# A transformer tower of four layers in f32: transposes by TensorE issued as ordinary products with the identity

### What is the reference?

```python
q, k = rope(x @ wq + bq), rope(x @ wk + bk)
probs = jax.nn.softmax(jnp.einsum('bqhd,bkhd->bhqk', q, k) / sqrt(32))   # layer 0 adds a causal mask
out = jnp.einsum('bhqk,bkhd->bqhd', probs, v)
```

```python
h = h + attn0(ln(h)); h = h + ffn0(ln(h))     # softmax attention; base + routed low-rank experts
h = h + attn1(ln(h)); h = h + ffn1(ln(h))     # sigmoid attention; routed low-rank experts
h = h + scan2(ln(h)); h = h + ffn2(ln(h))     # selective scan; base + Fourier branch
h = h + attn3(ln(h)); h = h + ffn3(ln(h))     # softmax attention; base + mixed low-rank experts
```

### What does the change do?

A helper `turn` issues `pe.matmul` with the same stationary operand (the data), the same moving operand (the identity) and the same output as `pe.transpose` had. It takes the place of `pe.transpose` at all seven places. Waits, order and buffers are those of before.

```diff
--- before.py
+++ after.py
@@ -319,6 +319,10 @@
             return mm
 
 
+        def turn(pe, out, x, unit):
+
+            return pe.matmul(out, x, unit, start=True, stop=True)
+
         def gemm3(pe, out, w_of, x_of, kts=KT, first=True, last=True):
 
             for k in range(kts):
@@ -747,7 +751,7 @@
                 else:
                     pe.wait_ge(AC.sem, AC.at(f"pt{g}_{u - 2}", c))
                 for j in range(4):
-                    mm = pe.transpose(PS[0:S, 5 + u % 2, j * S:(j + 1) * S], s_buf[g % SB][:, j, u, :],
+                    mm = turn(pe, PS[0:S, 5 + u % 2, j * S:(j + 1) * S], s_buf[g % SB][:, j, u, :],
                                       const("ident", S)[:, 0:S])
                 mm.then_inc(PE.done(f"P{g}_{u}"), 1)
                 if u > 0:
@@ -968,7 +972,7 @@
                             else:
                                 pe.wait_ge(AC.sem, AC.at(f"pt{2 * b - LAG - 1}_3", c))
                             for k in range(KT):
-                                mm = pe.transpose(PS[0:S, 5 + k // 4, k % 4 * P:k % 4 * P + P],
+                                mm = turn(pe, PS[0:S, 5 + k // 4, k % 4 * P:k % 4 * P + P],
                                                   vT[:, k, b * S:(b + 1) * S], ident)
                             mm.then_inc(PE.done(f"Vt{b}"), 1)
                         if g < GROUPS:
@@ -1179,7 +1183,7 @@
                                 elif what == "comb":
                                     pe.wait_ge(V.sem, V.at("comb", c))
                                     for b in range(CB):
-                                        mm = pe.transpose(PS[0:EXPERTS, 1, b * S:(b + 1) * S], comb[:, b, :],
+                                        mm = turn(pe, PS[0:EXPERTS, 1, b * S:(b + 1) * S], comb[:, b, :],
                                                           const("ident", S)[:, 0:S])
                                     mm.then_inc(PE.done("comb0"), 1)
                                     ln_p1(pe, n)
@@ -1253,7 +1257,7 @@
                 for x in "qkv":
                     pe.wait_ge(V.sem, V.at(f"{x}sum"))
                     for f in range(2):
-                        mm = pe.transpose(PS[:, 1, f * HDH:(f + 1) * HDH], rows[x][:, f * P:(f + 1) * P],
+                        mm = turn(pe, PS[:, 1, f * HDH:(f + 1) * HDH], rows[x][:, f * P:(f + 1) * P],
                                           const("ident", HDH)[:, 0:HDH])
                     mm.then_inc(PE.done(f"{x}t"), 1)
 
@@ -1361,7 +1365,7 @@
                             else:
                                 pe.wait_ge(AC.sem, AC.at(f"vt{b - 2}", c))
                             for k in range(KT):
-                                mm = pe.transpose(PS[0:S, VT_BANK[b] + k // 4, k % 4 * P:k % 4 * P + P],
+                                mm = turn(pe, PS[0:S, VT_BANK[b] + k // 4, k % 4 * P:k % 4 * P + P],
                                                   x[:, k, b * S:(b + 1) * S], ident)
                             mm.then_inc(PE.done(f"Vt{b}"), 1)
                         pe.wait_ge(LA.sem, LA.at("square", n))
@@ -1943,7 +1947,7 @@
                     for b in range(CB):
                         for f in range(2):
                             o = (b % 2) * 256 + f * P
-                            mm = pe.transpose(PS[0:S, 5 + b // 2, o:o + P], vT[:, f, b * S:(b + 1) * S], ident)
+                            mm = turn(pe, PS[0:S, 5 + b // 2, o:o + P], vT[:, f, b * S:(b + 1) * S], ident)
                     mm.then_inc(PE.done("Vt0"), 1)
                     for g in range(GROUPS + LAG):
                         if g < GROUPS:
@@ -2104,7 +2108,7 @@
                                 pe.wait_ge(AC.sem, AC.at("query", c))
                                 mm = pe.matmul(PS[0:CB, 1, 8:8 + EXPERTS], query, keys, start=True, stop=True)
                             elif what == "turn":
-                                mm = pe.transpose(PS[0:EXPERTS, 1, 32:32 + CB], score, const("ident", CB)[:, 0:CB])
+                                mm = turn(pe, PS[0:EXPERTS, 1, 32:32 + CB], score, const("ident", CB)[:, 0:CB])
                             elif what == "mix":
                                 pe.wait_ge(AC.sem, AC.at("turned", c))
                                 for j in range(NJ):
```

### What did one profiled run look like?

The page is one execution under the profiler, slowest core; times in us unless marked ns, Lnnn a source line. Parts: engine busy times, 40 slices in busy tenths (PEclk is TensorE's granted clock), DMA queues, the critical chain, the costliest instruction groups (busy, mean ns, idle before and its releaser), DMA issues. The chain is left out here.

```text
span 5188.1 us, 86777 instructions
## 1 busy us (share of the span) xinstructions
PE 4036.1 (78%) x34338; PEld 3182.7 (61%) x34338; DVE 3360.4 (65%) x3435; ACT 1437.2 (28%) x2628; POOL 1246.1 (24%) x670
## 2 busy tenths in 40 slices
PE   0379888998888978865766676668978888887888
PEld 0267666776666768754444454445767777775666
DVE  8764546545455654466999999995666556664444
ACT  1432223212221113212444444441022222222000
POOL 2321323213230000001555565550012111220000
PEclk9788777887778988777999999989976677667999
DMA  0410000000020000000000000001010000002000
GB/s 24 156 57 26 26 18 10 26 26 26 18 99 17 0 0 0 9 0 37 34 34 33 34 33 34 33 7 64 0 49 2 2 1 2 2 2 78 18 18 26
DMA packets 18205, 140.07 MB, mean 27 GB/s; under 512 B 3772, under 2 KB 4424, under 8 KB 6504
## 3 DMA queue, kind: packets, MB, share of 16 engines
q1 hardware_dynamic: 17896, 135.48, 6.7%
HBM read 109.65 MB, written 24.76 MB: 26 GB/s over the span
## 5 line engine op out<-in xcount | busy, mean ns | idle before, releaser
L325 PE MATMUL banks<-arena 128*128 128x260 bf16 x4864 | 1358.4, 279 | 185.7 <-DVE arena L379 99.5
L326 PE MATMUL banks<-arena 128*128 128x260 bf16 x4864 | 1348.9, 277 | 0.0
L327 PE MATMUL banks<-arena 128*128 128x260 bf16 x4864 | 1348.3, 277 | 0.0
L1559 POOL TENSOR_TENSOR arena<-arena 128x1040 f32<-128x1040 f32 x256 | 629.3, 2458 | 1317.5 <-POOLq L1487 889.6
L1657 PE MATMUL banks<-arena 128*128 128x260 f32 x2048 | 569.2, 427 | 221.4 <-DVE arena L1592 220.6
L325 PEld LDWEIGHTS banks<-arena 128*128 128x128 bf16 x4864 | 476.0, 98 | 292.1 <-issue 156.6
L1657 PEld LDWEIGHTS banks<-arena 128*128 128x128 f32 x2048 | 406.6, 207 | 381.3 <-DVE arena L1592 316.5
L1580 DVE TENSOR_TENSOR_SCAN arena<-banks,arena 128x1040 f32<-128x1040 f32 x256 | 591.7, 2311 | 8.3 <-issue 5.0
L326 PEld LDWEIGHTS banks<-arena 128*128 128x128 bf16 x4864 | 482.8, 99 | 123.8 <-issue 14.5
L1620 ACT ACTIVATE banks<-arena 128x256 f32<-128x256 f32 x1024 | 425.8, 463 | 375.3 <-DVE arena L1580 375.3
L327 PEld LDWEIGHTS banks<-arena 128*128 128x128 bf16 x4864 | 474.9, 98 | 83.1
(11 more groups left out here) (232 smaller groups left out, 5294.7 us busy)
## 6 DMA issues: line engine op xcount, KB each, us to landing
arena<-bc_scratch SPq DMA_DIRECT2D x8, 4160.0 KB, 13.7
arena<-h_scratch SPq DMA_DIRECT2D x16, 1040.0 KB, 4.9
arena<-in_qkv_w SPq DMA_DIRECT2D x12, 1024.0 KB, 4.9
h_scratch<-arena SPq DMA_DIRECT2D x1, 8320.0 KB, 22.4
out_h<-arena SPq DMA_DIRECT2D x8, 1040.0 KB, 3.9
arena<-in_base_w SPq DMA_DIRECT2D x8, 1024.0 KB, 8.0
h_scratch<-arena SPq DMA_DIRECT2D x7, 1040.0 KB, 4.6
arena<-h_scratch SPq DMA_DIRECT2D x1, 7280.0 KB, 21.3
```

The lines of the kernel that those rows point to most:

```text
L325: pe.matmul(out, w_of(k, 0), x_of(k, 0), start=first and k == 0, stop=False)
L326: pe.matmul(out, w_of(k, 0), x_of(k, 1), start=False, stop=False)
L327: mm = pe.matmul(out, w_of(k, 1), x_of(k, 0), start=False, stop=last and k == kts - 1)
L1559: g.tensor_tensor(st[i % ST], ux[:, m, :].unsqueeze(1).broadcast_to([P, UN, CT]), words(BC_AT + slot * BC_W + q * UW, UN, CT), ALU.mult).t ...
```

### How fast was the old version?

| | before |
|---|---|
| time, median of 3 executions (lowest to highest) | 5194.68 us (5191.52 to 5196.03) |
| profiled execution: its time, its span | 5190.13 us, 5188.1 us |
| PE (TensorE products) busy | 4036.1 us (78%), 34338 instructions |
| PEld (TensorE weight loads) busy | 3182.7 us (61%) |
| DVE (VectorE) busy | 3360.4 us (65%) |
| ACT (ScalarE) busy | 1437.2 us (28%) |
| POOL (GpSimd) busy | 1246.1 us (24%) |
| mean granted TensorE clock | 0.833 of full speed |

### What happened to the run time?

Run time went up by 3.9%.

The kernel became slower: 5399.24 us (median of 4 executions, 5392.23 to 5403.7) against 5195.35 us (now the median of 4 executions), a ratio of 1.0388 with a 95% interval of 1.0369 to 1.0407, or about 204 us. The profiled execution has a span of 5401.7 us, and the mean granted clock is 0.83, as before.

What follows compares the result with a forecast made beforehand. TensorE sets layer 3's pace at half clock, VectorE at full. About 90 us return in layer 3, layer 0 stays near even, and some 20 us of losses elsewhere are offset: likeliest 5110 us, range 5010 to 5400 us.

Steps and rivals of the forecast that it cites:

- The other way that it had named: Strongest counter-case: the many small products don't lift the clock, giving 5400 us; slower overall had chance 0.43.
- each turn doubles: Softmax attention, layers 0 and 3: a 65-column transpose of 0.12 us becomes a product of 0.24 us at half clock.
- the loss would be near 200 us if the clock stayed at 0.50: At clock 0.50, probability turns add at most 245 us, value turns some tens more: about 5400 us.
- 245 us at most: Layers 0 and 3 at clock 0.50: 2048 turns of L750 times 0.12 us, nearly all of layer 3's half.
- I expect the clock to move instead: Softmax attention: without transposes, the granted clock leaves 0.50; at full clock turns cost as before, scores and products halve.
- the 90 us that were to come back in layer 3: Layer 3's attention at the full clock: about 1.4 us saved in each of 64 groups, 90 us.
- a layer 0 that was to end near even: Layer 0's attention, with VectorE close behind TensorE, may end with about no net change.
- The gain expected at a full clock: Layer 3: a group falls from 7.08 us to 5.3 us, bound by VectorE.

### Why was the prediction wrong?

The main cause of the slowdown is that an ordinary f32 product is two instructions on TensorE where an f32 transpose is one, each as long as the transpose, in stages that run at a granted clock of 0.50, which the change did not lift, and where TensorE sets the pace (layer 3) or is the busiest engine (layer 0). With every turn issued as two transposes, so without an ordinary product, the kernel took 5387.75 us, 191 us more than before, against 204 us for the ordinary products; the ratios, 1.0363 (1.0345 to 1.0380) and 1.0388 (1.0369 to 1.0407), overlap. The doubled count thus accounts for 191 of the 204 us; whether the 12 us between the two medians are a further cost of ordinary products stays open.

The prediction's likeliest time was 5110 us, because it expected the clock to rise. The other way that it had named, that the many small products do not lift the clock and the time is 5400 us, is what happened (5399.24 us). Point by point, where a group is the scores, the turns and the value products of 16 heads:

- That each turn doubles was right. In layer 3 sixteen records of 65 columns take 2.02 us, (2.02 - 0.32)/15 = 0.11 us each, and each turn has two.
- That the loss would be near 200 us if the clock stayed at 0.50 was right. Its parts were sized less well. The 2048 turns of probabilities were put at 245 us at most, nearly all of layer 3's half, and cost 155 us when they alone were ordinary products (5352.45 us): 105 us in layer 3, 50 us in layer 0. In layer 3 a group grew by 1.52 us and not by 16 x 0.12 = 1.9 us, since an added instruction took 0.11 us and the first eight turns now cover a wait of 0.19 us for ScalarE's copy; in layer 0 TensorE had been idle for 10.18 of 48 us, which can have taken up some of it. By difference, the turns of the values and the few others make up the rest, about 49 us.
- The step that failed is "I expect the clock to move instead". The prediction took it that the transposes keep the clock low, because TensorE was nearly always busy at 0.50 and part of that work was transposes. After the change layer 3 runs 64 us of ordinary products without a gap, 64.00 of 64 us busy, and the granted clock is 0.50 throughout. So neither idle time nor the transposes were what held it. With that step fell the 90 us that were to come back in layer 3 (105 us were lost) and a layer 0 that was to end near even (82 us were lost).
- What let the clock rise shows when only the shape is changed. With the same ordinary turns given 128 rows in place of 65, at the same count and the same 2.02 us per sixteen, the clock of the profiled execution rose to 1.00 in seven of the eight chunks (of 4 images) of layer 3, a group there fell from 8.60 to 5.91 us, and the kernel took 5286.39 us. With transposes of 128 rows and 128 columns the clock rose as well, and the kernel took 5219.93 us. So the shape of the turns made the difference, for the products their rows alone, and not whether they were transposes. They did not ensure it: in the one chunk left (the fourth) of the run with 128-row products the clock stayed at 0.50 for the whole attention, and why is open. How rows and columns weigh against each other, and whether it matters what the added rows hold, was not tried.
- The Trainium skill (TensorE: Matmul & The Clock Gate, Part 4) says that transposes do not count as busy in the same way. The run with 128-row transposes disagrees: 1.00 in a stretch where 65x65 transposes had 0.50. The measurement decides.
- The gain expected at a full clock, a group of layer 3 bound by VectorE near 5.3 us, was nearly the right size: 5.91 and 5.83 us were measured in the two runs that reached it. (The sum had a slip: from 7.08 to 5.3 us is 1.8 us, and 1.4 us a group was counted, without a reason.) It did not hold there, though. At the full clock TensorE waits for VectorE, and after a wait of 2.40 us the clock was back at 0.50.

The lesson in reasoning: rows that would have told were in the trace before. Layer 3's group held 3.8 us of ordinary value products in 7.08 us at 0.50, which made it doubtful that transposes were what kept the clock down:

```profile
4430.22 1.07 PE L739 MATMUL banks<-arena 65*32 65x65 f32 x8 [0.19 <-ACT arena L710]
...
4431.85 1.07 PE L739 MATMUL banks<-arena 65*32 65x65 f32 x8
...
4433.49 1.70 PE L739 MATMUL banks<-arena 65*32 65x65 f32 x16
```

And in layer 1 of the kernel before, the clock falls from 1.00 to 0.50 within a run of ordinary f32 products of 65 rows (L1377), with TensorE busy for all of the time; it is back at 1.00 in the run of 128-row products (L1353, from 2136.27 us). The timeline row, then windows (stretch, length, busy time and count of PE, PEld, DVE, ACT and POOL, granted clock, DMA share, GB/s):

```profile
2122.31 9.15 PE L1377 MATMUL banks<-arena 65*128 65x65 f32 x64
...
2124.00:2128.00 4.00, 4.00 (x35) 4.00 (x35) 3.14 (x6) 0.71 (x2) 0.00 (x0) 0.92 0.00 0
2128.00:2132.00 4.00, 4.00 (x19) 3.90 (x19) 3.96 (x3) 0.00 (x0) 0.00 (x0) 0.50 0.00 0
...
2136.00:2140.00 4.00, 4.00 (x66) 3.89 (x66) 2.32 (x1) 0.00 (x0) 0.00 (x0) 1.00 0.00 0
```

### What carries over to other kernels?

Count the instructions before replacing an f32 transpose by an f32 product: here the product was two instructions, and where TensorE set the pace this was paid nearly in full (1.52 us a group for 16 more instructions of 0.11 us). When a busy TensorE has a low granted clock, look at the rows that its products use before blaming transposes: here 128 rows in place of 65 let the clock rise with products and with transposes alike, though not in every chunk. In the runs that reached the full clock TensorE then waited for VectorE, and behind such waits the clock fell again; so a stage's next limit belongs in the sum for a higher clock.

### What did the runs show of the hardware that was not expected?

- A TensorE that is busy for 64.00 of 64 us can stay at a granted clock of 0.50, with products of 65x65, 65x32 and 32x65 operands.
- Going from 65 to 128 rows in the stationary operand cost no time per instruction (2.02 us for sixteen at the half clock either way), and the clock rose from 0.50 to 1.00 in seven of the eight chunks of layer 3.
- With f32 transposes of 128 rows and 128 columns the granted clock rose too; eight of them take 1.97 us at the half clock.
- In the two stretches that were followed, groups of 5.9 us kept 1.00 until TensorE waited 2.40 us (2.54 us in the run with transposes); then it was at 0.50 again. In another chunk of the run with transposes it fell behind a wait of 1.26 us.
